# A selective scan with mixture bias on eight cores: two hoisted scans are moved ahead of the sum of y

### What does this kernel compute?

```python
def _L0_attn_ref(x, A_log, D, x_proj_w, dt_proj_w, dt_proj_b):
    A = -jnp.exp(A_log)
    xp = jnp.einsum('bld,rd->blr', x, x_proj_w)
    dt_in, B, C = xp[..., :128], xp[..., 128:144], xp[..., 144:]
    dt = jax.nn.softplus(jnp.einsum('blr,dr->bld', dt_in, dt_proj_w) + dt_proj_b)
    dA = jnp.exp(dt[..., None] * A)                 # 16 states per channel
    dBx = dt[..., None] * B[:, :, None, :] * x[..., None]
    h = dA_t * h + dBx_t                            # scan over time
    y = jnp.einsum('bdn,bn->bd', h, C_t)            # for each t
    return y + D * x
def _L0_ffn_ref(hidden, router_weight, router_bias, expert_bias):
    scores = softmax(hidden @ router_weight.T + router_bias)   # 64 experts
    # w_dense holds the 8 largest scores of a token, w_sum their sum
    return hidden * w_sum + w_dense @ expert_bias
xn = _layernorm(x)                                  # x: (4, 2048, 4096) f32
out = x + _L0_attn_ref(xn, ...) + _L0_ffn_ref(xn, ...)
```

### What does the change do?

The block that ends the sum of y (lines 578 to 591) is moved behind the two exponentials and the two scans of the next tile, and stays ahead of the next tile's two products with C. Nothing is added or removed.

```diff
                         m_gp[(g + 1, k)] = gp.inc(gi)
-                V.wait_ge(gp.h, m_gp[(g, 113)])
-                dve.inc(V.tensor_tensor(h_all[:, 8 * TB : 9 * TB],
-                                        h_all[:, 8 * TB : 9 * TB],
-                                        h_all[:, 12 * TB : 13 * TB], Op.add))
-                V.wait_ge(act.h, m_bmev[g])
-                V.tensor_tensor(y_sb[:, dsl], y_sb[:, dsl], bm_sb[:], Op.add)
-                V.wait_ge(gp.h, m_gp[(g, 120)])
-                V.wait_ge(dve.h, dve.v)
-                dve.inc(V.tensor_tensor(h_all[:, 0:TB], h_all[:, 0:TB],
-                                        h_all[:, 8 * TB : 9 * TB], Op.add))
-                V.wait_ge(dve.h, dve.v)
-                V.tensor_tensor(y_sb[:, dsl], y_sb[:, dsl], h_all[:, 0:TB],
-                                Op.add)
-                m_ydone[g] = dve.inc(V.engine_nop())
                 if pipe_next:
                     A.wait_ge(dve.h, m_u[g + 1])
                     for n2 in (0, 1):
...
                         m_scan[(g + 1, n2)] = dve.inc(V.engine_nop())
+                V.wait_ge(gp.h, m_gp[(g, 113)])
+                dve.inc(V.tensor_tensor(h_all[:, 8 * TB : 9 * TB],
+                                        h_all[:, 8 * TB : 9 * TB],
+                                        h_all[:, 12 * TB : 13 * TB], Op.add))
+                V.wait_ge(act.h, m_bmev[g])
+                V.tensor_tensor(y_sb[:, dsl], y_sb[:, dsl], bm_sb[:], Op.add)
+                V.wait_ge(gp.h, m_gp[(g, 120)])
+                V.wait_ge(dve.h, dve.v)
+                dve.inc(V.tensor_tensor(h_all[:, 0:TB], h_all[:, 0:TB],
+                                        h_all[:, 8 * TB : 9 * TB], Op.add))
+                V.wait_ge(dve.h, dve.v)
+                V.tensor_tensor(y_sb[:, dsl], y_sb[:, dsl], h_all[:, 0:TB],
+                                Op.add)
+                m_ydone[g] = dve.inc(V.engine_nop())
+                if pipe_next:
                     for n2 in (0, 1):
                         if n2 == 0:
                             V.wait_ge(dve.h, m_ydone[g])
```

### What does the profiler show before the change?

The page is one execution under the profiler, slowest core; times in us unless marked ns, Lnnn a source line. Parts: engine busy times, 40 slices in busy tenths (PEclk is TensorE's granted clock), DMA queues, the critical chain, the costliest instruction groups (busy, mean ns, idle before and its releaser), DMA issues. The chain is left out here.

```text
span 3508.5 us, 23939 instructions; the slowest of 8 cores (3491.7 to 3508.5 us)
## 1 busy us (share of the span) xinstructions
PE 335.2 (10%) x1289; PEld 159.4 (5%) x1312; DVE 2846.4 (81%) x3054; ACT 969.1 (28%) x2334; POOL 2305.7 (66%) x1798
## 2 busy tenths in 40 slices
PE   0500000000050000000005000000000500000000
PEld 0200000000020000000002000000000200000000
DVE  3659999999555999999954699999995479999998
ACT  0023333333002333333300333333330033333333
POOL 0048888888205888888810688888880078888887
PEclk9955555555575555555557555555555755555555
DMA  5030000000203000000021200000002210000000
GB/s 157 1 103 13 15 14 13 12 12 13 99 7 102 12 13 13 13 12 12 12 99 32 77 12 12 12 13 13 12 13 99 67 42 13 12 13 12 12 12 15
DMA packets 96295, 108.95 MB, mean 31 GB/s; under 512 B 11060, under 2 KB 76724, under 8 KB 93752
## 3 DMA queue, kind: packets, MB, share of 16 engines
q1 hardware_dynamic: 96120, 107.42, 10.3%
HBM read 90.33 MB, written 17.05 MB: 31 GB/s over the span
## 5 line engine op out<-in xcount | busy, mean ns | idle before, releaser
L499 DVE TENSOR_TENSOR_SCAN p<-p,hst,db_sb 128x512 f32<-128x512 f32 x904 | 1131.7, 1290 | 211.8 <-POOL db_sb L474 150.5
L474 POOL TENSOR_TENSOR db_sb<-u_sb,arena 128x512 f32<-128x512 f32 x768 | 954.1, 1263 | 0.0
L524 POOL TENSOR_TENSOR h_all<-h_all 128x512 f32<-128x512 f32 x512 | 665.2, 1299 | 356.9 <-DVEq L620 259.8
L432 ACT ACTIVATE p<-dt_sb,a_sb 128x512 f32<-128x512 f32 x904 | 619.0, 689 | 757.3 <-DVEq L503 743.7
L518 DVE TENSOR_TENSOR h_all<-p,arena 128x512 f32<-128x512 f32 x904 | 586.7, 687 | 0.0
L395 POOL TENSOR_TENSOR db_sb<-u_sb,arena 128x512 f32<-128x512 f32 x12 | 14.9, 1267 | 780.0 <-DVEq L389 780.0
L573 POOL TENSOR_TENSOR db_sb<-u_sb,arena 128x512 f32<-128x512 f32 x180 | 290.8, 1640 | 46.5 <-DVEq L569 46.5
L641 PE MATMUL p<-idf,y_sb 128*128 128x128 f32 x256 | 69.6, 428 | 2600.9 <-DVEq L591 2600.9
L532 POOL TENSOR_TENSOR h_all<-h_all 128x512 f32<-128x512 f32 x192 | 243.0, 1266 | 0.0
L465 ACT ACTIVATE hst<-p 128x1 f32<-128x1 f32 x896 | 138.3, 160 | 168.2 <-DVEq L521 166.0
L173 DVE TENSOR_REDUCE cols<-arena 128x1 f32<-128x4096 f32 x16 | 69.6, 4412 | 120.3 <-DMA arena<-x 120.3
(11 more groups left out here) (78 smaller groups left out, 1150.7 us busy)
## 6 DMA issues: line engine op xcount, KB each, us to landing
arena<-x SPq DMA_DIRECT2D x16, 2048.0 KB
arena<-bcs SPq DMA_DIRECT2D x128, 256.0 KB
xres<-xh SPq DMA_DIRECT2D x256, 64.0 KB
out<-outsb SPq DMA_DIRECT2D x256, 64.0 KB, 1.7
arena<-wcat SPq DMA_DIRECT2D x1, 3584.0 KB
h_all<-dtw SPq DMA_DIRECT2D x1, 1024.0 KB
wsb<-bcs SPq DMA_DIRECT2D x4, 256.0 KB
h_all<-eb SPq DMA_DIRECT2D x1, 512.0 KB
```

Of the source, the lines that this page charges most:

```text
L432: m_da[n] = act.inc(A.activation(pda[:], dt_sb[:, dsl], AF.Exp, bias=0.0, scale=a_sb[:, dc * N + n : dc * N + n + 1]))
L474: gi = G.tensor_tensor(db_sb[:, (k & 3) * TB : (k & 3) * TB + TB], u_sb[:, dsl], arena[:, k * TB : (k + 1) * TB], Op.mult)
L499: V.tensor_tensor_scan(psc[:], pda[:], db_sb[:, (n & 3) * TB : (n & 3) * TB + TB], hst[:, dc * N + n : dc * N + n + 1], Op.mult, Op.add)
L524: gi = G.tensor_tensor(h_all[:, m0 * TB : (m0 + 1) * TB], h_all[:, m0 * TB : (m0 + 1) * TB], h_all[:, (m0 + 1) * TB : (m0 + 2) * TB], Op.add)
```

### How fast was the old version?

| | before |
|---|---|
| time, median of 2 (us) | 3515.87 (3511.6 to 3520.15) |
| profiled execution, its time (us) | 3510.03 |
| its span on the slowest core (us) | 3508.5 |
| spans of the 8 cores (us) | 3491.7 to 3508.5 |
| VectorE busy (us) | 2846.4 (81%) |
| GpSimd busy (us) | 2305.7 (66%) |
| ScalarE busy (us) | 969.1 (28%) |
| TensorE busy (us) | 335.2 (10%) |
| mean granted TensorE clock | 0.544 |

### Did it help?

The kernel now needs 1.3% more time.

| | before | after |
|---|---|---|
| time, median (us) | 3510.05 (6 runs) | 3555.87 (7 runs) |
| spans of the 8 cores, profiled execution (us) | 3491.7 to 3508.5 | 3535.9 to 3560.8 |
| VectorE busy (us) | 2846.4 | 2704.1 |
| GpSimd busy (us) | 2305.7 | 2237.3 |
| ScalarE busy (us) | 969.1 | 967.9 |

The changed kernel takes 1.0126 times the time of the kernel before, 95% interval 1.0112 to 1.0141: about 44 us more. The median of before is here that of all its runs. The changed kernel's lines 598, 602, 605 and 608 are the additions of lines 579, 583, 586 and 589, its line 581 is line 595, and its line 591 is line 605.

What follows compares the result with a forecast made beforehand. At 60 tile boundaries the prediction took the end of the sum of y, with the 4.86 us chain behind it, to set the pace: 3515.9 + 60 x 0.93 (56 us) = 3572 us, 8 times in 10 within 3538 to 3602 us.

Steps and rivals of the forecast that it cites:

- 0.95 us of idle VectorE ahead of the scans: At each tile boundary, first exponential ends about 1252.15, scan 0 starts near 1252.25, leaving VectorE idle 0.95 us.
- the additions are slow because GpSimd works beside them: Before the end of the sum of y: additions beside GpSimd's products take 1.56 to 1.75 us, line 586 alone 0.68.
- line 579 is held to about 1.1 us by GpSimd's last product: First addition behind the moved scans: GpSimd's products end near 1255.4, so it takes about 1.1 us.
- The larger price that was thought possible: One more addition falls beside GpSimd, 0.7 us stays: 60 x 1.6, 3612 us; slower by over 2% had chance 0.24.
- 60 x 0.93: Sum of y ends 0.93 us later at each of 60 tile boundaries, 56 us in all.
- VectorE's idle time takes up all that the new order saves behind the sum of y: Between sum of y and scan of state 2: the 4.86 us chain stays as it is, VectorE idles there instead.

### Why the prediction came out right, and where its terms were off

The prediction said 3572 us, 56 us slower, from one mechanism: two scans placed ahead of the sum of y make that sum end later, and a chain of 4.86 us on other engines hangs on its end. The time was 3555.87 us, 46 us slower, and the mechanism is the measured one. Of the 16 us between the two times, 6 are in the base, 3515.9 us where six runs have 3510.05, and 10 in the price of the change.

**The main cause.** The change puts two scans of the next tile ahead of the additions that end the sum of y. At 56 of the 60 tile boundaries the next scan on VectorE, that of state 2, waits for a chain that begins when the sum of y is done: transposes and a matmul, the softplus of the tile after, two exponentials, the state copies. This chain is 4.86 us before and 4.85 after. The sum of y ends 5.51 us behind the first exponential before and 6.36 after, 0.85 us later, and no other stretch of the tile changed by more than 0.02 us. When that chain was cut, by moving the softplus and the two matmuls to the middle of the tile and giving the expert mix a second buffer, the same reordering turned from 46 us slower to 66 us faster (3473.67 to 3407.41 us).

**The step "0.95 us of idle VectorE ahead of the scans"** held: 0.96. It is a part of the later end, but idle time as such is not the price. With the chain cut it is still 0.96 us and the new order wins; with one addition put into the gap the idle time fell by 0.61 us, the sum of y came 0.34 us earlier, and the kernel gained 18 us, near 60 x 0.34 = 20 and not 60 x 0.61 = 37.

**The step "the additions are slow because GpSimd works beside them"** held. Alone they take 0.68 to 0.69 us, beside a product 1.56 to 1.75. In the old order, with two of GpSimd's three products moved behind the sum of y, two additions fell to 0.68 and 0.69 us and the kernel to 3394.16 us. In the changed kernel this relief is large: from start to start three additions take 0.60 + 0.78 + 0.69 = 2.07 us where they took 1.67 + 1.85 + 1.56 = 5.08, 3.01 us less. It does not pay for the rest. Behind the first exponential VectorE starts its scans at 0.86 us where it started those additions at 0.43, the scans take 2.41 us, and the first addition, now behind them, 1.02: 0.43 + 2.41 + 1.02 - 3.01 = 0.85 us. The Trainium skill, "SBUF — State Buffer", section "SBUF: two separate sides", says that VectorE and GpSimd share one pair of ports as an exclusive lock, which an operation of VectorE with two inputs in SBUF and an operation of GpSimd that reads SBUF both need. By that, additions are held and scans with an operand in PSUM are not; the traces agree: three products take 3.71 us beside the scans and 4.86 us beside the additions.

**The step "line 579 is held to about 1.1 us by GpSimd's last product"** held: the first addition takes 1.09 us there. The larger price that was thought possible, a second addition that still falls beside GpSimd, did not come: the other three take 0.68, 0.68 and 0.69 us.

**The term that was mis-sized** is the factor, "60 x 0.93". The sum of y comes 0.85 us later by the rows, not 0.93: the two scans and the held addition were put in with their full durations, 2.48 and about 1.1 us, and measured from start to start they take 2.41 and 1.02. And at 4 of the 60 boundaries, those into the last tile of a time block, no softplus stands behind the sum of y; there VectorE itself sets the start of the scan of state 2, and the new order saves 1.12 us. 56 x 0.85 - 4 x 1.12 = 43 us, near the 46 measured; with the 0.88 us that the tiles are further apart it is 45. That VectorE's idle time takes up all that the new order saves behind the sum of y was read from an ordinary boundary and applied to all 60.

### What carries over to other kernels?

Ask of each result in a boundary who waits for it, and how long the chain behind it is. An engine's own busy time can fall by 142 us while the kernel slows, when the order delays the one result on which the other engines' serial chain hangs. Here one repair was on the far side: cut the chain (issue the next tile's small matmul and softplus where their engines idle, and give the mix a buffer of its own), and the order that lost became the one that wins. A larger one, of 116 us, was to leave the order and move two of GpSimd's products out of the stretch ahead of that result. The two were not run together. And before counting boundaries, look for those that lack a part of the chain.

### What was not expected of the hardware?

An addition of VectorE that is held by GpSimd's product ends 0.54 to 0.56 us behind that product, less than the 0.68 us that it takes alone, in all four places that were read: 0.54 in the kernel before (1256.97 against 1251.57 + 4.86 = 1256.43), 0.54 in the changed one, 0.55 with one addition put ahead of the scans and 0.56 with two of the products moved behind the sum of y (1263.83 against 1261.75 + 1.52 = 1263.27). So filling the gap with an addition while the products stayed where they were did not take the hold away; it handed it to the next addition. The one put ahead overlapped the first product by 0.40 us, and the three products took 3.96 us there instead of 3.71.
